# Layer 0 of a four-layer recurrent kernel: explicit per-engine step orders in place of a round-robin

**Profile.** The page is one execution under the profiler, slowest core; times in us unless marked ns, Lnnn a source line. Parts: engine busy times, 40 slices in busy tenths (PEclk is TensorE's granted clock), DMA queues, the critical chain, the costliest instruction groups (busy, mean ns, idle before and its releaser), DMA issues. The chain is left out here.

```text
span 715.7 us, 12285 instructions
## 1 busy us (share of the span) xinstructions
PE 643.3 (90%) x4114; PEld 408.7 (57%) x4114; DVE 450.0 (63%) x972; ACT 365.6 (51%) x845; POOL 186.2 (26%) x178
## 2 busy tenths in 40 slices
PE   6897999999989999889987998998988988899896
PEld 2783534896856766566655443454655656544353
DVE  0847654663457438574877588655867678566654
ACT  4424575437654615655685432463575478353331
POOL 2000173055381007454545000000245116300000
PEclk9997899999999999979999999999999999999998
DMA  7900032465543211000000000000000000000000
GB/s 307 354 3 0 5 109 64 129 183 172 158 143 110 71 45 29 15 1 9 23 2 1 1 1 15 1 0 16 2 0 3 2 0 3 0 1 1 15 1 15
DMA packets 24045, 35.97 MB, mean 50 GB/s; under 512 B 2792, under 2 KB 14800, under 8 KB 23472
## 3 DMA queue, kind: packets, MB, share of 16 engines
q1 hardware_dynamic: 21008, 27.97, 11.9%
q0 software_dynamic: 2976, 7.21, 3.5%
HBM read 26.00 MB, written 9.18 MB: 49 GB/s over the span
## 5 line engine op out<-in xcount | busy, mean ns | idle before, releaser
L1155 ACT ACTIVATE arena<-bank 128x512 f32<-128x512 f32 (+8 forms) x224 | 125.7, 565 | 137.0 <-PE bank L546 64.0
L1155 ACT ACTIVATE arena<-bank,arena 128x128 f32<-128x128 f32 (+1 forms) x244 | 88.0, 387 | 98.7 <-PE bank L546 47.4
L546 PE MATMUL bank<-arena,w 128*128 128x512 f32 (+2 forms) x272 | 122.0, 568 | 7.5 <-ACT arena L1155 6.6
L546 PE MATMUL bank<-arena 128*64 128x128 f32 (+6 forms) x1088 | 123.6, 328 | 1.7 <-ACT arena L1155 1.5
L546 PEld LDWEIGHTS bank<-arena 128*64 128x64 f32 (+4 forms) x1088 | 89.2, 168 | 31.0 <-issue 13.2
L546 PE MATMUL bank<-xn_b,w 128*128 128x512 f32 (+1 forms) x192 | 91.1, 598 | 4.9 <-DVE arena L2371 3.5
L546 PE MATMUL bank<-arena,work 128*128 128x128 f32 x624 | 81.9, 278 | 4.9 <-DVE arena L2093 2.7
L546 PEld LDWEIGHTS bank<-arena,work 128*128 128x128 f32 x624 | 75.6, 192 | 15.7 <-issue 14.2
L546 PEld LDWEIGHTS bank<-arena,w 128*128 128x128 f32 (+1 forms) x272 | 45.5, 188 | 44.7 <-issue 27.9
L546 PEld LDWEIGHTS bank<-xn_b,w 128*128 128x128 f32 (+1 forms) x192 | 34.5, 189 | 43.0 <-issue 29.2
L2461 POOL DMA_INDIRECT slots_in<-arena x32 | 34.1, 1064 | 90.4 <-ACT arena L1155 82.1
(11 more groups left out here) (223 smaller groups left out, 909.7 us busy)
## 6 DMA issues: line engine op xcount, KB each, us to landing
work<-in_ew SPq DMA_DIRECT2D x46, 256.0 KB, 2.9
slots_in<-work SPq DMA_DIRECT2D x2, 1472.0 KB, 18.2
arena<-slots_in SPq DMA_DIRECT2D x10, 256.0 KB, 3.8
slots_out<-arena POOLq DMA_DIRECT2D x10, 256.0 KB, 3.0
w_ew<-in_ew SPq DMA_DIRECT2D x1, 2048.0 KB, 12.4
w<-in_p SPq DMA_DIRECT2D x1, 1840.5 KB, 10.3
w<-in_p SPq DMA_DIRECT2D x1, 1297.0 KB, 10.8
w<-in_p SPq DMA_DIRECT2D x1, 1092.0 KB
```

The lines of the kernel that those rows point to most:

```text
L546: return nc.tensor.matmul(o, lhsT, rhs, start=start, stop=stop, skip_group_check=True)
L1155: return nc.scalar.activation(o, i, f, bias=bias, scale=scale, **kw)
```

**Old kernel.**

- median of 3 runs: 717.27 us (714.98 to 717.73)
- the profiled execution: 717.51 us, span of the trace 715.7 us
- busy over the span: TensorE (PE) 90%, VectorE (DVE) 63%, ScalarE (ACT) 51%, GpSimd (POOL) 26%
- mean granted TensorE clock: 0.973 of full speed
- TensorE's waits over 1 us up to 75 us: 6.3 us for the load of x, 2.3 us for DVE at L1891 (layer 1), 1.4 us for DVE at L1761, 1.1 us in three waits for DVE at L1843

**Computes.**

```python
xn = _layernorm(x, axis=-1)
# s: linear attention with a memory, D_MEM = 32
sigma_q, sigma_k = elu_plus_one(xn @ w_q.T), elu_plus_one(xn @ w_k.T)
v = xn @ w_v.T
kv_cumsum = cumsum(einsum('bsd,bse->bsde', sigma_k, v), axis=1)
k_cumsum = cumsum(sigma_k, axis=1)
local = einsum('bsd,bsde->bse', sigma_q, kv_cumsum) / clip(einsum('bsd,bsd->bs', sigma_q, k_cumsum), EPS)
mem = (sigma_q @ memory) / clip(sigma_q @ memory_norm, EPS)
s = (sigmoid(gate) * mem + (1 - sigmoid(gate)) * local) @ w_o.T
# g: shared product plus one expert product, weighted by the top two of 7 gate logits
g = _silu(xn @ W_shared.T + weight(top2(softmax(xn @ W_gate))) * (xn @ W_expert.T) + bias)
x = x + s * g
```

**Modification.** Each engine gets a tuple of steps for layer 0, a letter for the step and a digit for the group (0 and 1 are batch 0, 2 and 3 batch 1), and `in_order` runs them. The generators `layer0` are split into one function per step with the same instructions; the parts on the ScalarE and the VectorE that are cut below are split in this way and nothing else. The shared product (`W`) is a step of its own ahead of the numerators (`N`), into a bank of the slow ring; the expert product (`Y`) moves behind the scores and from the slow to the quick ring. One step of layer 1 (`F`, centring of batch 0) is done before the last output products (`O2`, `O3`). The gate weights (`w`), the copies of the memory (`m`) and small constants (`f`, `c`) have places of their own in the list. The load of the constants is cut in two: `center` and `mean` first (256 of 1384 columns), the rest after x and the projection weights of layer 0. Waits are for single memsets where they were for all of them.

```diff
@@ -70,6 +70,14 @@
 ROUTE3_STEPS = [{6: 1, 7: 1, 9: 2, 10: 3}, {0: 3, 1: 4}]
 ATT_SIDE = [{4: 1, 5: 1, 6: 2, 7: 2, 8: 1}, {3: 1, 4: 1, 6: 1, 7: 2, 8: 2, 9: 3}]
 ROOM = 25952
+TENSOR0 = ("n0", "n1", "v0", "v1", "n2", "n3", "A0", "B0", "v2", "v3", "A1", "W0", "W1", "B1", "A2", "B2", "A3", "B3",
+           "K0", "K1", "S0", "W2", "S1", "W3", "K2", "K3", "S2", "Y0", "S3", "Y1", "Y2", "Y3", "N0", "N1", "C0", "N2", "C1",
+           "O0", "N3", "O1", "C2", "m0", "F0", "O2", "C3", "O3")
+SCALAR0 = ("q0", "q1", "l0", "p0", "l1", "p1", "q2", "q3", "E0", "l2", "p2", "l3", "p3", "V0", "E1", "V1", "E2", "V2",
+           "E3", "V3", "c0", "G0", "G1", "G2", "G3", "T0", "C0", "T1", "C1", "T2", "T3", "C2", "C3")
+VECTOR0 = ("n0", "n1", "m0", "Q0", "n2", "n3", "L0", "Q1", "L1", "f0", "Q2", "L2", "Q3", "L3", "S0", "S1", "A0", "A1",
+           "S2", "S3", "A2", "w0", "Y0", "A3", "Y1", "Y2", "Y3", "D0", "Z0", "D1", "Z1", "D2", "Z2", "X0", "D3", "X1", "Z3",
+           "c0", "X2", "X3")
 FIRST = ("F0", "F0", "F0", "S0.0", "F0", "F0", "S0.0", "F0", "F0", "F0", "M0.0", "M0.0", "F0", "M0.1", "M0.1", "F0",
          "M0.0", "M0.1", "C0", "S0.0", "S0.1", "M0.0", "S0.1", "M0.1", "S0.1")
 BESIDE = {0: ("M0.0", "M0.1", "F1"), 1: ("M0.0", "F1"), 2: ("M0.1",), 4: ("F1",), 5: ("F1",), 6: ("F1",), 7: ("F1",), 8: ("F1",), 9: ("F1",),
@@ -98,7 +106,7 @@
 
 
 
-CONST = [("ident", P), ("center", P), ("mean", P), ("causal", P), ("ones", P), ("iota", 24), ("older", L * NE),
+CONST = [("center", P), ("mean", P), ("ident", P), ("causal", P), ("ones", P), ("iota", 24), ("older", L * NE),
          ("older_t", L), ("newer_t", L), ("onset", NE * 4 * (L + 1))]
 CONSTB = [("ident", P), ("above", P), ("sel_p", EP3 * P)]
 
@@ -390,7 +398,7 @@
         banks = ctx.enter_context(nc.psum_tensor("bank", [P, 8, GT], F32))
         bank = [banks[:, i] for i in range(8)]
 
-        ready = {n: sem(f"loaded_{n}") for n in ("input", "second", "first", "one", "experts", "blank", "two", "three")}
+        ready = {n: sem(f"loaded_{n}") for n in ("input", "second", "proj", "consts", "first", "one", "experts", "blank", "two", "three")}
         stores, scattered = sem("stores"), [sem(f"scattered_{n}") for n in range(B)]
         rows_out_sem = [sem(f"rows_out_{i}") for i in range(2)]
         fetched_sem = [sem(f"fetched_{g}") for g in range(G)]
@@ -429,14 +437,11 @@
             turn = {"quick": 0, "slow": 0}
             owner = {}
 
-            def staggered(layer, now):
-
-                left = [(n, g, layer(g)) for n in range(B) for g in range(G)]
-                while left:
-                    for job in list(left):
-                        now[1] = job[0]
-                        if next(job[2], "end") == "end":
-                            left.remove(job)
+            def in_order(order, stages, now):
+
+                for name in order:
+                    now[1], g = divmod(int(name[1]), G)
+                    stages[name[0]](g)
                 now[1] = 0
 
             @block.sync
@@ -445,9 +450,11 @@
                 ov = out.rearrange("b p t -> (b p) t")
 
                 for name, pieces in (
-                        ("input", ((const[:], cf), (xs[:, 0], xv[0:P]))),
+                        ("input", ((const[:, 0:2 * P], cf[:, 0:2 * P]), (xs[:, 0], xv[0:P]))),
                         ("second", ((xs[:, 1], xv[P:2 * P]),)),
-                        ("first", ((w0t[:], p0), (w0s[:], s0), (w1b[:], b1), (w1s[:], s1),
+                        ("proj", ((w0t[:], p0),)),
+                        ("consts", ((const[:, 2 * P:], cf[:, 2 * P:]),)),
+                        ("first", ((w0s[:], s0), (w1b[:], b1), (w1s[:], s1),
                                    (w_bg[:], bg.rearrange("k a -> a k").to_broadcast([P, 32])))),
                         ("one", ((w1t[:], p1), (w_eb2, eb2))),
                         ("experts", ((w_ew2[:].rearrange("p (e j d) -> p e j d", e=E1, j=HJ), ew2),))):
@@ -556,38 +563,58 @@
                     mm(fresh("quick", "var", l, g)[:], mean[:],
                        (sq if l else sq0[now[1]])[:, g]).then_inc(*step("var", l, g))
 
-                def layer0(g):
-                    n, j = now[1] * G + g, now[1]
-                    xg = xn0[j][:, gs(g)]
+                def norm0(g):
+                    if g == 0:
+                        pe.wait_ge(ready["second" if now[1] else "input"], 16 if now[1] else 32)
+                    norm(0, g)
+
+                def variance0(g):
+                    variance(0, g)
+
+                def queries_keys(g):
+                    pe.wait_ge(ready["proj"], 16)
                     pe.wait_ge(*at("xn", 0, g))
                     o = fresh("quick", "qk0", g)
-                    mm(o[0:2 * DM], W0["wqk"], xg).then_inc(*step("qk0", g))
-                    yield
+                    mm(o[0:2 * DM], W0["wqk"], xn0[now[1]][:, gs(g)]).then_inc(*step("qk0", g))
+
+                def keys_values(g):
                     o = fresh("quick", "kvg0", g)
                     for c in range(C):
-                        i = mm(o[:, c * KVG:(c + 1) * KVG], xg[:, cs(c)], W0["wkvg"])
+                        i = mm(o[:, c * KVG:(c + 1) * KVG], xn0[now[1]][:, gs(g)][:, cs(c)], W0["wkvg"])
                     i.then_inc(*step("kvg0", g))
-                    o = fresh("slow", "y0", g)
-                    for c in range(C):
-                        i = mm(o[:, cs(c)], xg[:, cs(c)], W0["wex"])
-                    i.then_inc(*step("y0", g))
-                    yield
+
+                def shared0(g):
+                    o = fresh("slow", "ff", 0, g)
+                    mm(o[:], W0["wsh"], xn0[now[1]][:, gs(g)], stop=False)
+
+                def key_value(g):
+                    n = now[1] * G + g
                     o = fresh("quick", "kv0", g)
                     pe.wait_ge(*at("vtok0", g))
                     pe.wait_ge(*at("ktok0", g))
                     for c in range(C):
                         i = mm(o[0:DM, c * 64:c * 64 + 64], ktok[:, n, c], vtok0[:, n, c])
                     i.then_inc(*step("kv0", g))
-                    yield
+
+                def scores0(g):
+                    n = now[1] * G + g
                     o = fresh("quick", "a0", g)
                     pe.wait_ge(*at("sgk", g))
                     for c in range(C):
                         i = mm(o[:, cs(c)], sgk[:, n, cs(c)], sgq[:, n, cs(c)])
                     i.then_inc(*step("a0", g))
-                    yield
+
+                def expert0(g):
+                    o = fresh("quick", "y0", g)
+                    for c in range(C):
+                        i = mm(o[:, cs(c)], xn0[now[1]][:, gs(g)][:, cs(c)], W0["wex"])
+                    i.then_inc(*step("y0", g))
+
+                def numerators(g):
+                    n, j = now[1] * G + g, now[1]
+                    pe.wait_ge(ready["consts"], 16)
                     pe.wait_ge(*at("ysc", g))
-                    ff = fresh("slow", "ff", 0, g)
-                    mm(ff[:], W0["wsh"], xg, stop=False)
+                    ff = bank[reached["ff", 0, g, "bank"]]
                     for c in range(C):
                         i = mm(ff[:, cs(c)], ysc[:, n, c], ident[:], start=False, stop=c == C - 1)
                     i.then_inc(*step("ff", 0, g))
@@ -602,16 +629,28 @@
                         local = 2 * c * (DM + 1)
                         i = mm(o[:, local:local + DM + 1], att[:, n, c], vtok0[:, n, c, 0:DM + 1], start=False)
                     i.then_inc(*step("num0", g))
-                    yield
+
+                def combined0(g):
                     o = fresh("quick", "ct0", g)
                     pe.wait_ge(*at("ctok", g))
                     for c in range(C):
-                        i = nc.tensor.transpose(o[0:DM, cs(c)], ctok[:, n, c], ident[:])
+                        i = nc.tensor.transpose(o[0:DM, cs(c)], ctok[:, now[1] * G + g, c], ident[:])
                     i.then_inc(*step("ct0", g))
-                    yield
+
+                def out0(g):
                     o = fresh("slow", "s", 0, g)
+                    pe.wait_ge(ready["first"], 16 * 4)
                     pe.wait_ge(*at("comb0", g))
-                    mm(o[:], S0["wo"], comb0[:, n]).then_inc(*step("s", 0, g))
+                    mm(o[:], S0["wo"], comb0[:, now[1] * G + g]).then_inc(*step("s", 0, g))
+
+                def mean_bias(g):
+                    pe.wait_ge(ready["first"], 16 * 4)
+                    mm(fresh("quick", "mb")[0:ST, 0:2], mean[:, 0:ST], w1b[:, 4:6]).then_inc(*step("mb"))
+
+                def first_norm(g):
+                    now[:] = [1, 0]
+                    advance(FIRST[0])
+                    now[:] = [0, 0]
 
                 def front():
                     for g in range(G):
@@ -1093,22 +1132,11 @@
                             mm(o[:], w_out3[:], o3[:, g]).then_inc(*step("s", 3, g))
 
 
-                for n in range(B):
-                    now[1] = n
```

(184 more changed lines are left out.)

**Forecast.** No engine was taken as full throughout layer 0; TensorE is 90% busy afterwards. Batch 0's merge at 55 instead of 63.3 us gains 8.3 us, late output products return about 1 us: 717.3 - 7.8 = 709.5 us, range 704.5 to 713.8.

**Outcome.** Run time went up by 0.84%.

The changed kernel takes 724.91 us (median of 20 executions) against 717.69 us: ratio 1.0084, 95% interval 1.0053 to 1.0115. It is slower, not faster.

The account below looks back on a forecast made before the run.

Parts of the forecast that it names:

- the forecast of 7.8 us faster: Whole kernel: the earlier end of layer 0 passes through a TensorE 90% busy to the end, 717.3 - 7.8 = 709.5 us.
- The low clock should be milder, which the 12.6 us already assume.: Layer 0: the 0.66 clock of 35 to 40 us softens; four numerators of 1.05 + 2.11 us take 12.6 us.
- the forecast for the stage: Layer 0, first numerator to merge: numerators 12.6 us, output products 2.2, transposes about 1.5, last denominators and merge about 1.5.
- The first numerator at 37 us.: Layer 0: shared products now stand ahead and VectorE has about 21 us of work, so numerators start no earlier than before.
- The late output products give back about 1 us.: Seam to layer 1: batch 1's two output products ahead of layer 1's variance cost about 1 us, some filling a wait.
- The early variances: Start of layer 0: batch 0's variances before batch 1's centring bring the first normalised group 3 us or more forward.
- the smaller first load: Kernel start: 128 KB of constants instead of 692 KB ahead of the first batch, about 1.3 us earlier.
- The strongest counter-case: Layer 0: fixed orders cause waits, banks free late, first numerator about 46 us, longer half clock: about 721 us; slower 0.04.

**Why the prediction was wrong.**

**The main cause.** The changed kernel is slower because TensorE is granted a lower clock: a median of 0.964 over 22 executions. The kernel before has 0.969 over 25 executions of a later series; beside the change its clock was not recorded, and the line below puts it at 0.976. What lowers it, as far as the runs show, is that the change takes the four dense shared products (128 rows, 512 columns) out of the numerator stage of layer 0, where each group has transposed adds and 16 thin products. In the profiled execution the clock is at half (1.2 GHz) from about 51.5 to 65 us. The fourth group's 16 thin instructions take 3.82 us instead of 2.11 us, and an output product 2.07 us instead of 1.12 us.

Two runs test this, from both sides. The kernel before, with only its four shared products left out (4.4 us less work), ran at half clock from 34 to 61 us in its trace and took 0.71% longer (interval 0.26 to 1.15%; 0.3% in the medians over all executions). Its mean clock was 0.952 to 0.962 in all ten executions, while 11 of 25 of the kernel before had 0.975 or more. The changed kernel, with the shared products computed a second time beside the numerators, had 0.980 to 0.992 in three of ten executions, where the changed kernel as it stands had none of 22 above 0.973. It took 724.75 us all the same, and with the shared products moved back beside the numerators the changed kernel took 727.28 us, with its low clock ahead of that stage instead. So no run won the lost time back, and how much of the median's loss arises in this stage is not shown.

The Trainium skill, in "TensorE: Matmul & The Clock Gate", section "Part 1: The HAM clock gate", says that "the default state is throttled, and activity releases the throttle" and knows two levels. The rows agree on the two levels, 1.00 and 0.50. They add that an engine recorded as busy all the time, with 128-row adds between 32-row products, can be held at 0.50 for over 20 us (the kernel with the shared products left out).

**How much of the difference is the clock.** Each execution has a span and a mean clock. A straight line through 25 executions of the kernel before is span = 702 us + 578 us x (1 - clock), and one through 22 of the changed kernel is 702 us + 575 us x (1 - clock). The lines coincide: at one clock the two kernels take the same time (719.2 and 719.3 us at 0.970). Against the line of the kernel before, the versions lie so (medians over all executions; single executions scatter about the line by some 1 us):

| version | span | clock | the line at that clock | difference |
|---|---|---|---|---|
| the changed kernel | 723.15 us | 0.964 | 722.7 us | +0.4 us |
| changed, shared products back beside the numerators | 725.5 us | 0.9595 | 725.3 us | +0.2 us |
| changed, shared products computed twice | 722.95 us | 0.9685 | 720.1 us | +2.8 us |
| changed, layer 1's centring put back | 723.2 us | 0.966 | 721.6 us | +1.6 us |
| before, shared products left out | 722.0 us | 0.957 | 726.8 us | -4.8 us |

Work added or taken away shows at an equal clock, as +2.8 us for 4.4 us more and -4.8 us for 4.4 us less; the clock ate the saving. The change itself gained nothing there. So two things make up the 15.0 us between the forecast of 7.8 us faster and the measured 7.2 us slower. About 7 us are the lower clock (the kernel before's median span of 715.9 us beside the change stands for 0.976 on the line, and 0.012 x 578 us is 6.9 us), and about 8 us are a gain that is not there at an equal clock. The line is a correlation; the runs above give the direction. Why the same kernel is granted 0.973 in one execution and 0.955 in the next was not settled.

**Why there was no gain at an equal clock.** TensorE over the stretch up to layer 1's first narrow products (128x8), which begin at 70.25 us before and at 74.14 us after the change (length, busy time, count, granted clock, DMA share, GB/s):

```profile
0.00:70.25 70.25, 57.98 (x291) 0.93 0.47 169
0.00:74.14 74.14, 64.20 (x290) 0.86 0.46 160
```

It was idle for 12.3 us before and 9.9 us after. The new orders and loads took away 2.3 us of idle time, 0.9 us of it by the earlier start, and there was little more to take: of the 12.3 us, 6.3 us are the wait for the first load and 2.3 us the last wait, for layer 1's normalisation, which stayed at 2.1 us. To bring the merge forward the forecast put other products behind it, but they stand ahead of layer 1's variance and had to be done all the same. The half clock costs about 5 us before ((1 - 0.93) x 70.25 us) and about 10 us after ((1 - 0.86) x 74.14 us). Less idle time and more half clock come out at some 3 us later, by this estimate; measured are 3.9 us.

**"The low clock should be milder, which the 12.6 us already assume."** This step failed: the forecast put the cost of a lower clock at nothing. The sum took four numerators at the full-clock price (4 x 3.16 = 12.6 us), although the same plan took away the dense products around which those prices had been read. The first three kept the price, the fourth's add and thin products took 2.07 + 3.82 us instead of 1.05 + 2.11 us, and what followed was at half speed too. I forecast the second merge of batch 0 done at 55 us; it was done at 61.28 us. Of the 6.3 us, 3.9 us were lost before the first numerator (next step, 40.89 instead of 37 us) and 2.4 us behind it: 20.4 us from there to the merge, where 18 us had been forecast. In the quickest execution of the version with the shared products computed twice the clock held through this stage, and the merge was done at 60.80 us, 20.3 us after the stage began; less the 4.4 us of extra work that is 15.9 us. So by this estimate the half clock cost 4.5 us here, and the forecast for the stage had 2.1 us to spare.

**"The first numerator at 37 us."** The forecast had the shared products ahead of the numerators and 37 us still. The first numerator came at 40.89 us. The lead of 3.6 us at the first normalised group (12.21 against 15.80 us) was real, and so was the earlier start of TensorE (5.35 against 6.29 us). But TensorE has its own sum. Up to its first shared product it was busy for 27.4 us before; with the four shared products, about 4.4 us, now ahead of the numerators, that is 31.8 us, and from 5.35 us on it ends at 37.1 us only if nothing waits. It waited 1.7 us (1.40 us of it for the VectorE, at 27.99 us), and the granted clock of 0.66 from 30 to 35 us cost another 1.7 us. That makes 40.5 of the 40.89 us.

**"The late output products give back about 1 us."** They gave back more. (The forecast had two output products of batch 1 behind layer 1's centring and ahead of its variance.) From layer 1's centring to its first narrow products the kernel before took 70.25 - 61.96 = 8.3 us, the changed one 74.14 - 60.95 = 13.2 us. With the shared products computed twice and the clock full it was 70.21 - 59.72 = 10.5 us, so at least 2.2 us are the order. On TensorE two output products and a transpose stand in between, and on the ScalarE the copy that follows that transpose stands before the squares, which start at 67.19 us, 6 us after the centring began. The rows of the kernel before for this seam:

```profile
61.96 3.75 PE L546 MATMUL bank<-x,const 128*128 128x512 f32 x4
...
65.51 2.44 PE L546 MATMUL bank<-sq,const 128*128 128x512 f32 x4
...
70.25 3.56 PE L546 MATMUL bank<-w,arena 128*128 128x8 f32 x16 [2.30 <-DVE arena L1891]
```

Putting the centring back behind the output products left the time where it was (724.99 us, ratio 1.0071), so this order is not why the kernel became slower.

**What was right.** The early variances brought the first normalised group to 12.21 us where about 12 us had been forecast, and the smaller first load brought TensorE's start forward by 0.9 us where 1.3 us had been forecast. The strongest counter-case named late banks and "the half clock for longer", at 721 us: the half clock was its true part. A slower kernel was given 4 in 100, and the half clock only as a consequence of waits, where it came without a long wait.

**What to carry to other kernels.**

Read the granted clock of a stretch together with what TensorE does in it, and treat dense products between thin ones as part of that clock: a duration read from a mixed stage does not hold once the mix is changed. Moving dense work to fill one thin stage takes it from another: with the shared products among the projections and scores the low clock stood in the numerator stage, and with them beside the numerators it stood in the states and scores.

Count the bottleneck engine's idle time before forecasting what an order can win. Here 2.3 us of it went, and 8 us had been forecast.

When two versions are compared whose clock varies from one execution to the next, compare span against mean clock as well as the medians.

**What was not expected of the hardware.**

- Taking 4.4 us of TensorE work out of the kernel before won no time: ratio 1.0071 (1.0026 to 1.0115), medians over all executions 723.87 against 721.93 us, with a clock of 0.50 through five stretches of 5 us in which TensorE is recorded as busy all the time.
- One kernel, ten executions: 712.47 us at a mean clock of 0.992 and 728.07 us at 0.960, for the version with the shared products computed twice.
- With the same total of work, two of the shared products between the scores left the clock at half for 3 to 7 us around 30 to 35 us (three traces); without them there it was at half for some 13 us (one trace).
